# Convolution sums kept in PSUM banks through the DVE taps, with a new convolution order, in a bidirectional Mamba-2 and FP6 layer kernel

### Which function is being tuned?

```python
def mamba2(x, W_in, conv_w, conv_b, dt_bias, A_log, Dskip, norm_w, W_out):
    zxbcdt = x @ W_in.T
    z, xBC, dt = jnp.split(zxbcdt, [D_INNER, D_INNER + CONV_DIM], axis=-1)
    xBC = jax.nn.silu(depthwise_causal_conv(xBC, conv_w, conv_b))   # 4 taps, per channel
    xs, Bm, Cm = jnp.split(xBC, [D_INNER, D_INNER + NGROUPS * D_STATE], axis=-1)
    dt = jax.nn.softplus(dt + dt_bias)
    A = -jnp.exp(A_log)
    y = ssd(xh * dt[..., None], dt * A, Bm, Cm)        # scan in chunks of 128 tokens
    y = y + Dskip[None, None, :, None] * xh
    y = y * jax.nn.silu(z)
    y = y * jax.lax.rsqrt(jnp.mean(y * y, axis=-1, keepdims=True) + EPS) * norm_w
    return y @ W_out.T
```

### What was edited?

The sums of the 21 tiles of sets 0, 1, 2 and 3 now stay in the bank of their projection: ACT copies the bank to SBUF as before, then writes the center tap over the bank; `tap1` and `tap2` read and write the bank, and the last DVE tap of the tile writes the sum to SBUF, where POOL's `tap0_add`, where there is one, finds it. A bank comes free for the next projection at that last DVE tap instead of at `take_x`. Four banks take the projections in turn (the light states' bank joins them, and the halo goes to another). The sets are convolved in the order 0, 1, 2, 3, 4; light set 2 goes into the second half of the own output instead of the buffer of set 0. POOL starts 3 sums with the center tap instead of 7, all of them of set 4. The lists of steps of all four engines are new; the steps in them, but for four `pool_center` that become `center`, are the same.

```diff
@@ -71,12 +71,15 @@
 PROJECTED = [(s, j) for s in range(PARTS) for j in range(JX if s == OWN else JL)]
 
 
-CONV_SETS = (0, 1, 3, 2, 4)
+CONV_SETS = (0, 1, 2, 3, 4)
 CONVS = [(s, j) for s in CONV_SETS for j in range(JL if s < LIGHT else JX)]
 
 POOLED = {0, 1, 2, 4, 5, 6, 8, 9, 10, 12, 13, 14, 16, 17, 18, 20, 21, 24, 25}
 
-POOL_CENTERS = {11, 13, 15, 17, 19, 21, 23}
+POOL_CENTERS = {21, 23, 25}
+
+
+IN_BANK = len(PROJECTED)
 
 
 def convs_before(k, pooled):
...
@@ -313,8 +314,8 @@
         banks = [ctx.enter_context(nc.psum_tensor(f"bank{i}", [P, DI], F32)) for i in range(8)]
 
         turn_bank = lambda i: banks[i % 2]
-        proj_bank = lambda i: banks[2 + i % 3]
-        dt_bank, halo_bank, state_bank, wide_bank = banks[5], banks[6], banks[6], banks[7]
+        proj_bank = lambda i: banks[(2, 3, 4, 6)[i % 4]]
+        dt_bank, halo_bank, state_bank, wide_bank = banks[5], banks[7], banks[6], banks[7]
         x_bank = lambda i: banks[i % 2]
         e_bank = lambda half: banks[2 + half]
         yo_bank, s_bank, yd_bank = banks[4], banks[5], banks[6]
@@ -447,9 +448,27 @@
             s, j = CONVS[k]
             return rawl[:, s, j, shift:shift + SEG] if s < LIGHT else rawo[:, j, shift:shift + SEG]
 
+        def light_conv(s):
+
+            return cvl[:, s] if s < 2 else cvo[:, 1, 0:JL]
+
         def conv_of(k):
             s, j = CONVS[k]
-            return cvl[:, s % 2, j, :] if s < LIGHT else cvo[:, s - LIGHT, j, :]
+            return light_conv(s)[:, j, :] if s < LIGHT else cvo[:, s - LIGHT, j, :]
+
+        def sum_in(k):
+
+            return proj_bank(k)[:] if k < IN_BANK else conv_of(k)
+
+        def sum_out(k, which):
+
+            return conv_of(k) if k >= IN_BANK or which == (2 if k in POOLED else 0) else proj_bank(k)[:]
+
+        def bank_left(k):
+
+            if k in POOLED:
+                return tap2_done, k + 1
+            return dve_conv_done, convs_before(k + 1, False)
 
         def shift_of(k, which):
 
@@ -460,14 +479,15 @@
 
         def padded(eng, k):
 
-            s, _ = CONVS[k]
+            s, j = CONVS[k]
             if s == 0:
                 eng.wait_ge(zeros_made, 1)
             elif s < LIGHT:
                 eng.wait_ge(light_pads, s)
             else:
                 eng.wait_ge(*((front_made, LIGHT) if s == LIGHT else (back_made, PAD)))
-                eng.wait_ge(halo_taken, 2)
+                if j == JC:
+                    eng.wait_ge(halo_taken, 2)
 
         def ends(s):
 
@@ -488,15 +508,15 @@
         def room_for(eng, k):
 
             s, _ = CONVS[k]
-            if s < LIGHT:
-
-                need(eng, lb_turned, s - 1)
-                need(eng, lx_turned, (s - 1) * Q)
-            else:
+            if s in (LIGHT - 1, LIGHT):
 
                 eng.wait_ge(wil_made[0], 1)
                 eng.wait_ge(wil_made[1], 3)
                 eng.wait_ge(wq_turned, 1)
+            elif s == LIGHT + 1:
+
+                eng.wait_ge(lb_turned, LIGHT)
+                eng.wait_ge(lx_turned, LIGHT * Q)
 
         def center_made(k):
 
@@ -592,7 +612,7 @@
                 s, j = PROJECTED[i]
                 split(2 * j // JX)
                 pe.wait_ge(lo_taken, turns_before(s) + 2)
-                take(proj_bank(i), x_taken, i + 1)
+                take(proj_bank(i), *bank_left(i))
                 products(proj_bank(i)[:], weight_parts(XC + j * P, P),
                          normed_parts(s, slice(0, SEG))).then_inc(x_projected, 1)
 
@@ -659,7 +679,7 @@
                 pe.wait_ge(cvl_ready, s + 1)
                 take(wide_bank, lb_taken, s + 1)
                 for t in range(Q):
-                    last = pe.transpose(wide_bank[:, t * P:(t + 1) * P], cvl[:, s % 2, JB, t * P:(t + 1) * P], ident)
+                    last = pe.transpose(wide_bank[:, t * P:(t + 1) * P], light_conv(s)[:, JB, t * P:(t + 1) * P], ident)
                 last.then_inc(lb_turned, 1)
 
             def turn_lx(i):
@@ -667,7 +687,7 @@
                 pe.wait_ge(cvl_ready, s + 1)
                 take(x_bank(i), lx_taken, i + 1)
                 for j in range(JI):
-                    last = pe.transpose(x_bank(i)[:, j * P:(j + 1) * P], cvl[:, s % 2, j, t * P:(t + 1) * P], ident)
+                    last = pe.transpose(x_bank(i)[:, j * P:(j + 1) * P], light_conv(s)[:, j, t * P:(t + 1) * P], ident)
                 last.then_inc(lx_turned, 1)
 
             def light_state(i):
@@ -725,6 +745,7 @@
             def from_state(n):
                 cols = slice(chunk(n) * P, (chunk(n) + 1) * P)
                 pe.wait_ge(state_taken, 2 * LIGHT)
+                pe.wait_ge(cvo_ready, direction(n) + 1)
                 need(pe, st_done, states_before(n))
                 take(yo_bank, t_done, n + 1)
                 pe.matmul(yo_bank[:], cvo[:, direction(n), JC, cols], st[:, direction(n), n % 2, :],
@@ -957,7 +978,9 @@
             def one_tap(k, which, before, done):
                 padded(dve, k)
                 dve.wait_ge(*before)
-                v.scalar_tensor_tensor(conv_of(k), raw_of(k, shift_of(k, which)), tap_weight(k, which), conv_of(k),
+                if which == (2 if k in POOLED else 0) and k < IN_BANK:
+                    room_for(dve, k)
+                v.scalar_tensor_tensor(sum_out(k, which), raw_of(k, shift_of(k, which)), tap_weight(k, which), sum_in(k),
                                        ALU.mult, ALU.add).then_inc(done, 1)
 
             def tap1(k):
@@ -1224,6 +1247,11 @@
                 if i == 0:
                     act.wait_ge(cb_loaded, 16)
                 projected(act, k)
+                if k < IN_BANK:
+
+                    a.activation(proj_bank(k)[:], proj_bank(k)[:], ACT.Identity, scale=tap_weight(k, PAD),
+                                 bias=c("conv_b", k, 1)).then_inc(act_center_made, 1)
+                    return
                 room_for(act, k)
                 a.activation(conv_of(k), raw_of(k, PAD), ACT.Identity, scale=tap_weight(k, PAD),
                              bias=c("conv_b", k, 1)).then_inc(act_center_made, 1)
@@ -1240,7 +1268,7 @@
 
             def silu_light(s):
                 conv_done(act, convs_through(s))
-                a.activation(cvl[:, s % 2], cvl[:, s % 2], ACT.Silu).then_inc(cvl_ready, 1)
+                a.activation(light_conv(s), light_conv(s), ACT.Silu).then_inc(cvl_ready, 1)
 
             def silu_own(d):
                 conv_done(act, convs_through(LIGHT + d))
@@ -1272,6 +1300,7 @@
 
             def decays(n):
                 conv_done(act, convs_through(LIGHT - 1))
+                act.wait_ge(front_made, LIGHT)
                 need(act, yd_ready, n - 1)
                 for half in range(2):
                     act.wait_ge(e_ready, 2 * n + half + 1)
```

More of the change, by code:

```diff
@@ L101 @@
     "tensor": """
[L102 to L111, removed]
@@ L112 @@
-        diag_t diag_m from_state front_x front_e to_state from_state diag_t turn_u diag_m out_proj from_state
-        diag_t diag_m turn_u turn_u out_proj out_proj turn_u out_proj turn_qd turn_qd ffn ffn turn_qd turn_qd
-        ffn ffn""",
-    "vector": """
[L116 to L132, removed]
@@ new lines @@
+        turn_xn turn_xn project_x project_x turn_xn project_x turn_xn project_x project_x project_x project_dt
+        project_x turn_xn turn_xn project_x project_x project_dt project_x turn_xn project_dt turn_lb turn_xn
+        project_x turn_xn project_x project_dt project_x project_halo turn_weights project_x turn_lx project_x
+        project_x project_x project_x project_x turn_lx project_x project_x turn_lb project_z cumulate
+        project_z project_z turn_lx turn_lx light_state light_state turn_lx light_state light_state turn_lx
@@ new lines @@
+        project_z turn_lx light_state light_state turn_lx turn_lx light_state light_state turn_lb turn_lx
+        turn_lx turn_parts light_state turn_lx light_state front_e turn_ob front_x light_state light_state
+        front_e front_x make_g from_state diag_t front_x to_state front_x diag_m front_e from_state diag_t
+        to_state diag_m front_e diag_t from_state diag_m front_e to_state front_e diag_t from_state diag_m
+        front_x make_g turn_ob front_x front_x from_state diag_t to_state diag_m to_state front_x from_state
@@ new lines @@
+        front_e diag_t diag_m front_e diag_t from_state to_state diag_m turn_u from_state diag_t out_proj
+        diag_m turn_u turn_u out_proj out_proj turn_u out_proj turn_qd turn_qd ffn ffn turn_qd turn_qd ffn ffn""",
+    "vector": """
+        statistics group_shift statistics group_shift take_lo weight_low take_lo statistics group_shift tap1
+        tap2 tap1 tap2 take_lo take_lo statistics tap1 weight_round tap2 weight_round group_shift tap1
+        weight_round tap2 tap1 tap0 tap2 statistics tap1 tap1 tap2 group_shift weight_round take_lo take_lo
+        tap1 weight_round tap2 take_lo tap2 weight_round tap0 take_lo tap1 tap1 tap2 tap2 take_lo tap1 take_dt
```

(39 more changed lines are left out.)

### Where does the old version spend its time?

The page is one execution under the profiler, slowest core; times in us unless marked ns, Lnnn a source line. Parts: engine busy times, 40 slices in busy tenths (PEclk is TensorE's granted clock), DMA queues, the critical chain, the costliest instruction groups (busy, mean ns, idle before and its releaser), DMA issues.

```text
span 171.7 us, 2711 instructions; the slowest of 8 cores (169.0 to 171.8 us)
## 1 busy us (share of the span) xinstructions
PE 145.0 (84%) x808; PEld 107.7 (63%) x808; DVE 136.2 (79%) x268; ACT 103.0 (60%) x161; POOL 113.7 (66%) x129
## 2 busy tenths in 40 slices
PE   7939569997989889997465999999999999995383
PEld 2427448986967668753233767777877768973262
DVE  2353578999799997979998789998468594889971
ACT  2054698589846888598885893439995423221110
POOL 1672999999941338579646207997678997844441
PEclk9996999999999997899999699999999999999969
DMA  4999800000000000000000000000000000000002
GB/s 129 214 296 317 298 32 2 4 2 2 0 4 0 0 0 2 0 0 4 0 0 0 0 0 4 0 0 4 0 4 0 0 0 4 2 0 0 0 32 92
DMA packets 3262, 6.21 MB, mean 36 GB/s; under 512 B 560, under 2 KB 1840, under 8 KB 3248
## 3 DMA queue, kind: packets, MB, share of 16 engines
q1 hardware_dynamic: 3248, 6.04, 11.7%
HBM read 5.52 MB, written 0.52 MB: 35 GB/s over the span
## 4 chain that ended last, share of the span: by engine, by line
PE 63%; issue 16%; POOL 9%; DVE 6%; ACT 3%; POOLq 0%; DVEq 0%; ACTq 0%
PE bank L554 20%; PE bank L754 7%; PE bank L679 5%; PE bank L730 4%; PE bank L670 3%; PE bank L738 3%; PE bank L580 2%; PE bank L704 2%; PE bank L619 2%; PE bank L617 2%; PE bank L718 2%; PE bank L746 2%; PE bank L713 2%; PE bank L721 2%; POOL trs L1451 2%
## 5 line engine op out<-in xcount | busy, mean ns | idle before, releaser
L960 DVE SCALAR_TENSOR_TENSOR space_b<-space_a,cb,space_b 128x512 f32<-128x512 f32 x33 | 30.7, 956 | 1.8 <-ACT space_b L1228 1.7
L960 DVE SCALAR_TENSOR_TENSOR space_o<-rawo,cb,space_o 128x512 f32<-128x512 f32 x29 | 22.7, 811 | 0.7 <-POOL space_o L1388 0.7
L554 PE MATMUL bank<-xnh,wih 128*128 128x512 f32 x42 | 18.3, 436 | 3.5 <-DVE xnl L870 1.5
L1396 POOL TENSOR_TENSOR space_b<-space_b,tap 128x512 f32<-128x512 f32 x12 | 16.8, 1401 | 6.5 <-DVE space_b L960 3.3
L679 PE MATMUL bank<-space_x,btl 128*128 128x512 f32 x24 | 12.9, 635 | 5.3 <-DVE space_x L989 3.7
L554 PE MATMUL bank<-xnh,wil 128*128 128x512 f32 x42 | 17.3, 412 | 0.0
L554 PE MATMUL bank<-xnl,wih 128*128 128x512 f32 x42 | 17.1, 407 | 0.0
L1278 ACT ACTIVATE space_a<-bank 128x512 f32<-128x512 f32 x16 | 9.1, 597 | 10.1 <-PE bank L721 9.0
L754 PE MATMUL bank<-space_x,space_a 128*128 128x64 f32 x128 | 15.2, 272 | 0.0
L754 PEld LDWEIGHTS bank<-space_x,space_a 128*128 128x128 f32 x128 | 15.0, 192 | 0.0
L1396 POOL TENSOR_TENSOR space_o<-space_o,tap 128x512 f32<-128x512 f32 x7 | 10.2, 1465 | 6.8 <-DVE space_o L960 5.8
(11 more groups left out here) (196 smaller groups left out, 417.3 us busy)
## 6 DMA issues: line engine op xcount, KB each, us to landing
space_x<-x_light SPq DMA_DIRECT2D x2, 512.0 KB, 9.3
space_o<-w_in_t SPq DMA_DIRECT2D x2, 384.0 KB, 6.4
cb<-cblock SPq DMA_DIRECT2D x1, 640.0 KB, 10.9
space_x<-x_light SPq DMA_DIRECT2D x2, 256.0 KB, 3.2
space_o<-w_in_t SPq DMA_DIRECT2D x1, 512.0 KB, 8.8
xo<-x_own SPq DMA_DIRECT2D x1, 512.0 KB, 11.3
wo<-w_out_t SPq DMA_DIRECT2D x1, 512.0 KB, 10.0
out<-space_a SPq DMA_DIRECT2D x4, 128.0 KB, 1.7
```

What stands on the lines that cost most here:

```text
L554: done = pe.matmul(place, left[a](kk), right[b](kk), start=(at == 0), stop=(at == len(pairs) - 1))
L960: v.scalar_tensor_tensor(conv_of(k), raw_of(k, shift_of(k, which)), tap_weight(k, which), conv_of(k), ALU.mult, ALU.add).then_inc(done, 1)
L1396: g_.tensor_tensor(conv_of(k), conv_of(k), tap[:, i % 2, :], ALU.add).then_inc(pool_conv_done, 1)
```

### What were the times without the change?

| what | value |
|---|---|
| time, median of 3 runs | 173.74 us (173.49 to 174.09) |
| profiled execution: its own time | 174.18 us |
| profiled execution: span of the slowest core | 171.8 us (cores 169.0 to 171.8) |
| PE busy | 145.0 us, 84% |
| DVE busy | 136.2 us, 79% |
| POOL busy | 113.7 us, 66% |
| ACT busy | 103.0 us, 60% |

### What was predicted before the run?

It took DVE to set the pace until about 94 us and PE to be busy throughout from 110 to 130 us. 173.7 - 6.7 (shorter taps) + 0.7 (bank waits) = 167.7 us, range 164.0 to 173.0.

### Did it help?

Change in run time: -7.8%.

| | before | after |
|---|---|---|
| time, median | 173.78 us (173.49 to 174.09) | 160.52 us (160.04 to 162.32) |
| ratio to before | 1 | 0.922 (0.919 to 0.925) |
| span of core 3 in the profiled execution | 171.8 us | 158.4 us |

The change takes 13.3 us off, 7.8% by the ratio.

What follows compares the result with a forecast made beforehand.

Steps and rivals of the forecast that it cites:

- DVE sets the pace until about 94 us: Before about 94 us DVE paces the kernel; from 75 to 90 us it is busy 15.00 us, PE 10.35.
- A tap on a bank takes about 750 ns: Light sets' DVE taps, moved to banks, would take about 750 ns each instead of a mean of 974.
- The taps are stretched beside POOL's adds: Some light-set taps in SBUF are stretched beside POOL's adds: median 751 ns, mean 974, longest 1784.
- The gain is the 6.7 us of the stretched taps, and the filled gap of PE (7.1 us) is the same time, with nothing beside it: 30 shorter taps save 6.7 us of DVE, nearly all before 94 us; PE's 7.1 us gap is not added.
- The new order adds nothing to the faster taps: Convolving set 2 before set 3 fills PE's 7.1 us gap, the same microseconds as the taps' 6.7 us.
- Some 0.5 to 1 us of waiting for banks: Against the gains, waiting for projection banks costs an estimated 0.5 to 1 us, entered as 0.7.
- The feared case: Banks held through two taps stop projections during DVE's softplus or other work: 2 to 3 us more, 176 us; slower 0.17.

### Why the prediction had the side right and the size wrong

The main cause of the 13.3 us: while a convolution sum lies in SBUF, each DVE tap reads two SBUF operands, and such a tap and a POOL step stop each other. With the sum in a PSUM bank no tap on it is stretched (756 ns at most, 1784 before), DVE makes 42 taps instead of 28 in the first 64 us, and those of light set 2 are all done before the cumulative sums (last start 55.2 us instead of 89.4), and PE hardly idles between those sums and the last light state (0.3 us instead of 8.1). The number that shows it: the changed kernel with its sums alone put back into SBUF (its order, lists and four banks kept) took 174.4 to 175.7 us, and 161.5 us when they were returned to the banks; before the change the kernel took 173.8 us, and after it 160.5. With tap 1 alone on the bank it took 167.6 us.

The Trainium skill states this on its page "SBUF — State Buffer", in "Who interferes with whom": a DVE instruction with two SBUF inputs contends with a GpSimd instruction that reads SBUF, over a port pair that one of them holds for its whole instruction. This case's traces agree: in the kernel in which only tap 1 read a bank, taps with two SBUF operands took up to 4055 ns, and taps with one took at most 748.

Point by point:

- **DVE sets the pace until about 94 us.** Right for 75 to 94 us: PE's waits there ended mainly with DVE's `weigh` steps (3.7 us) and the SiLU of light set 2 (1.9 us), and PE's gap from 75 to 90 us closed (busy 14.82 us instead of 10.35) once DVE had less to do there (10.69 us instead of 15.00). For the time before that no row shows it: in the first 64 us DVE was busy for 47.98 us and PE for 53.43.
- **A tap on a bank takes about 750 ns.** Right: 734 to 747 ns at the median of each form, at most 756.
- **The taps are stretched beside POOL's adds.** Right, but POOL's other steps stretch them as well: in the kernel with tap 1 alone on the bank, the 4055 ns tap stood through POOL's splitting of a weight too.
- **The gain is the 6.7 us of the stretched taps, and the filled gap of PE (7.1 us) is the same time, with nothing beside it.** This is the step that failed. The gap itself came out about as sized: the idle time of PE between the cumulative sums and the last light state fell by 7.8 us. But the sum put two other terms at nothing. PE's granted clock no longer falls to the lower of its two levels (1.2 of 2.4 GHz) behind idle time there (mean 1.00 instead of 0.91), which is an estimated 3.0 us from matmuls timed at both levels; and 12 of its matmuls now come ahead of the stretch, the other 2.7 of 13.5 us. The time of DVE was sized too small as well: the first 64 us now hold 14 more taps, and shorter taps are 3.8 us of the room for them, beside 3.1 us from DVE's other steps and 2.9 us of idle time.

  The sum also counted only what POOL does to DVE, and not what the taps do to POOL. POOL's busy time in the first 64 us fell from 42.83 to 35.39 us with nearly the same steps. These are POOL's normalising steps of the own segment before, then after (ns; the same instruction, no operand changed):

```profile
L1358 POOL TENSOR_SCALAR space_n<-xo,rstd,shift x4: 550/1234/1502, 35.5 to 38.5; 128x256 f32<-128x256 f32 x4
```
```profile
L1387 POOL TENSOR_SCALAR space_n<-xo,rstd,shift x4: 551/552/659, 34.9 to 36.6; 128x256 f32<-128x256 f32 x4
```

  Their median fell from 1234 to 552 ns, and the last of them starts 1.9 us earlier; the last one of the light sets starts no earlier (29.0 us, 28.8 before). How the 13.3 us divide between the two directions was not measured.
- **The new order adds nothing to the faster taps.** Not settled. The order alone, with set 2 in SBUF of its own and nearly the old lists, brought nothing: 175.0 us beside 172.0 and 173.4 us of the kernel before, with DVE busy for all 15.00 us from 75 to 90. With the new lists and the sums in SBUF the cumulative sums slip to 75.4 us (63.9 after the change), and all is lost again. With the sums in the banks the cumulative sums start only 0.9 us earlier than before, but the last light state 13.5 us earlier (87.6 us instead of 101.1), and by then the taps of set 2 are long done; so the order seems to be what turns the time into a gain. This is argued and not shown, as the banks without the order were not run.
- **Some 0.5 to 1 us of waiting for banks.** Small, but above the estimate: PE waited 1.6 us in three waits for a tap to free a bank. The feared case, projections that stop whenever DVE does softplus work, did not come with four banks and with taps put between the softplus steps.

### What carries over to other kernels?

When the mean of an instruction's times is well above their median (here 974 ns and 751), look at what the other engines run beside the long ones, and count the stretch on both sides. A running sum that DVE reads and writes several times while POOL works was better kept in a PSUM bank here, with enough banks left that PE waited only 1.6 us for them. Where PE idles in a stretch, look at its granted clock behind the idle time: filling the gap gave back 3.0 us (an estimate) beside the gap's own 7.8. A new order of work and a faster step are not to be valued apart: here the order without the faster taps was worth nothing, and the faster taps without the order were not run.

### What did the runs show of the hardware that was not expected?

A DVE tap that is stopped by POOL goes next when POOL's step ends, and the POOL step behind that one waits in its turn. Over the traces of all seven kernels (the one before, the changed one and five variants), on all eight cores, there are 328 taps with two SBUF operands that took over 1000 ns; 327 of them ended 0.54 to 0.56 us after the end of the POOL step beside which they were issued. The same tap as the 4.05 us one, on core 1 of the same execution (timeline of DVE, then of POOL: start, us):

```profile
19.22 1.47 DVE L984 SCALAR_TENSOR_TENSOR space_b<-space_a,cb,space_b 128x512 f32<-128x512 f32 x1
```
```profile
18.85 1.28 POOL L1428 TENSOR_TENSOR space_b<-space_b,tap 128x512 f32<-128x512 f32 x1
20.09 2.86 POOL L1358 TENSOR_TENSOR wil<-space_o,wih 128x1024 fp32r<-128x1024 f32 x1
```

The tap ends at 20.69 us, 0.56 us after POOL's add, and POOL's next step takes 2.86 us, where it took 2.40 on core 3. There the tap stood through both steps; it is the only one of the 328 that did, and why is open. And the stop doesn't depend on what the tap writes: taps that read a bank and wrote SBUF took at most 748 ns beside POOL steps.
